# Fetching 46 weight tiles in pairs: 23 transfers of 2 MB in place of 46 of 1 MB

### What does this kernel compute?

```python
def enc(W1, b1, g, be, W2, b2):          # x: (1024, 2048), W1, W2: (2048, 2048)
    h = gelu(_ln(x @ W1.T + b1, g, be))
    return (h @ W2.T + b2).reshape(Bsz, 4, 512)
sr = enc(er_W1, ..., er_W2, er_b2)       # four products with 16 MB of weights each
si = enc(ei_W1, ..., ei_W2, ei_b2)
# q, k, v, o projections (512 x 512), 8-head attention over 4 tokens, a rotation by
# int_Wr, int_Wi for each token, weights by cos(phase) * strength, a measurement,
# layer norm and gelu: z (1024, 512)
h = relu(concat([z, r_x], axis=1) @ W_top1 + b_top1)
y = relu(h @ W_top2 + b_top2) @ W_top3   # (1024, 1)
```

### What was edited?

Stream tiles 8 to 53 (the second half of ER1, all of EI1 and ER2, and the first six tiles of EI2) are fetched two at a time. The host puts two neighbouring tiles side by side, so that a partition's row is 16 KB, and one transfer of 2 MB writes two neighbouring slots once the second of them is free. Both tiles of a pair wait for one semaphore, `pair_in`. The splitting, the matmuls and the other tiles stay as they were.

```diff
+PAIRED = range(8, 3 * KT + EI2_BEFORE_Q)
...
+        pair_in = [sem(f"pair_in{i}") for i in range(RING // 2)]
...
         def landed(s):
-            i, earlier = place(s)
-            return raw_in[i], 16 * (earlier + 1)
+            i = place(s)[0]
+            if s in PAIRED:
+                return pair_in[i // 2], 16 * sum(place(x)[0] == i for x in range(PAIRED[0], s + 1))
+            return raw_in[i], 16 * sum(place(x)[0] == i and x not in PAIRED for x in range(s + 1))
...
-                for s in range(RING, SPLIT):
+                for s in range(RING, PAIRED[0]):
+                    load(s)
+                for s in PAIRED[::2]:
+
+                    sp.wait_ge(*used(before(s + 1)))
+                    i = place(s)[0]
+                    sp.dma_start(raw[:, i:i + 2, :], io["w_pairs"][(s - PAIRED[0]) // 2].rearrange(
+                        "p (t f) -> p t f", t=2)).then_inc(landed(s)[0], 16)
+                for s in range(PAIRED[-1] + 1, SPLIT):
                     load(s)
...
+    pairs = [np.concatenate(stream[s:s + 2], axis=1) for s in PAIRED[::2]]
-    shared = {"w_stream": np.stack(stream), "w_top2": wide(v["W_top2"]), "const": const,
+    shared = {"w_stream": np.stack(stream), "w_pairs": np.stack(pairs), "w_top2": wide(v["W_top2"]), "const": const,
```

### Where does the old version spend its time?

One profiled execution on the slowest core, in us unless ns is written; L12 is line 12 of the kernel. 1 busy time (PEld: TensorE's weight loads), 2 busy tenths in 40 slices (PEclk: granted clock), 3 DMA queues, 4 the chain that ended last, 5 costly groups with the idle time before them and its releaser, 6 DMA issues. The chain is left out here.

```text
span 412.0 us, 5180 instructions; the slowest of 8 cores (404.4 to 412.0 us)
## 1 busy us (share of the span) xinstructions
PE 389.5 (95%) x2163; PEld 316.5 (77%) x2163; DVE 301.1 (73%) x281; ACT 271.6 (66%) x291; POOL 11.3 (3%) x20
## 2 busy tenths in 40 slices
PE   2887999999999999899999999999999999999997
PEld 1555888676676767587888788788888899999987
DVE  3378778867889569679655779745989758899650
ACT  4465556899757897578855698767497685343323
POOL 5200000000000000000000000003000000000000
PEclk9996999999999999899999999999999999999999
DMA  8999999999999999999679963062215239891000
GB/s 210 307 333 324 328 329 325 326 329 328 331 329 327 321 325 329 323 288 297 225 226 318 346 232 103 2 204 61 86 61 205 102 109 334 273 288 70 2 2 0
DMA packets 14601, 95.33 MB, mean 231 GB/s; under 512 B 1752, under 2 KB 1753, under 8 KB 3442
## 3 DMA queue, kind: packets, MB, share of 16 engines
q1 hardware_dynamic: 14354, 94.90, 70.5%
q0 software_dynamic: 224, 0.10, 0.3%
HBM read 95.00 MB, written 0.00 MB: 231 GB/s over the span
## 5 line engine op out<-in xcount | busy, mean ns | idle before, releaser
L672 DVE TENSOR_TENSOR w_lo<-raw,w_hi 128x2048 fp32r<-128x2048 f32 x78 | 178.0, 2291 | 58.9 <-ACT w_hi L391 58.6
L391 ACT ACTIVATE w_hi<-raw 128x2048 fp32r<-128x2048 f32 x78 | 149.4, 1922 | 63.5 <-DMA raw<-w_stream 63.2
L1102 PE MATMUL ps<-w_lo,x_hi 128*128 128x512 f32 x124 | 36.4, 416 | 5.0 <-DVE w_lo L672 5.0
L1097 PE MATMUL ps<-w_hi,x_hi 128*128 128x512 f32 x124 | 36.3, 416 | 3.1 <-ACT w_hi L391 3.1
L1097 PE MATMUL ps<-w_hi,h_hi 128*128 128x512 f32 x128 | 35.9, 403 | 2.3 <-ACT w_hi L391 2.3
L1102 PE MATMUL ps<-w_lo,h_hi 128*128 128x512 f32 x128 | 36.0, 403 | 1.6 <-DVE w_lo L672 1.5
L1099 PE MATMUL ps<-w_hi,h_lo 128*128 128x512 f32 x128 | 35.1, 397 | 0.0
L1102 PEld LDWEIGHTS ps<-w_lo,x_hi 128*128 128x128 f32 x124 | 23.1, 196 | 15.3 <-DVE w_lo L672 11.0
L1099 PE MATMUL ps<-w_hi,x_lo 128*128 128x512 f32 x124 | 34.8, 404 | 0.0
L1097 PEld LDWEIGHTS ps<-w_hi,x_hi 128*128 128x128 f32 x124 | 23.4, 197 | 11.8 <-ACT w_hi L391 6.1
L1102 PEld LDWEIGHTS ps<-w_lo,h_hi 128*128 128x128 f32 x128 | 23.3, 190 | 10.7 <-DVE w_lo L672 6.4
(11 more groups left out here) (195 smaller groups left out, 612.2 us busy)
## 6 DMA issues: line engine op xcount, KB each, us to landing
raw<-w_stream SPq DMA_DIRECT2D x78, 1024.0 KB, 12.8
head_top_x<-w_stream SPq DMA_DIRECT2D x4, 1024.0 KB, 9.5
head_meas<-w_stream SPq DMA_DIRECT2D x2, 1024.0 KB, 10.1
x_raw<-xT SPq DMA_DIRECT2D x4, 256.0 KB, 13.6
raw<-w_stream SPq DMA_DIRECT2D x4, 256.0 KB, 5.9
extra_raw<-w_stream SPq DMA_DIRECT2D x1, 1024.0 KB, 4.8
head_x<-xT SPq DMA_DIRECT2D x1, 1024.0 KB, 7.2
head_post<-w_stream SPq DMA_DIRECT2D x1, 1024.0 KB, 9.3
```

Source lines behind the costliest of these rows:

```text
L391: act.activation(w_tile(s)[0], raw_tile(s), ACT.Identity).then_inc(hi_done, 1)
L672: dve.tensor_tensor(lo, raw_tile(s), hi.bitcast(F32), ALU.subtract).then_inc(lo_done, 1)
L1097: pe.matmul(ps[:, base + j, :], hi[:, k, :], wh[:, j * BANK:(j + 1) * BANK], start=False, stop=False)
L1102: last = pe.matmul(ps[:, base + j, :], hi[:, k, :], wl[:, j * BANK:(j + 1) * BANK], start=False, stop=k == KT - 1)
```

### How fast was the old version?

| | before |
|---|---|
| time, median of 3 runs | 410.16 us (408.76 to 417.38) |
| the profiled execution | 413.93 us |
| its span, slowest core (all: 404.4 to 412.0) | 412.0 us |
| PE busy | 389.5 us (95%) |
| VectorE (DVE) busy | 301.1 us (73%) |
| ScalarE (ACT) busy | 271.6 us (66%) |
| packets, MB, mean rate of the DMA | 14601, 95.33 MB, 231 GB/s |
| landing of a weight tile, median from issue | 12.8 us |

### What was expected?

The prediction took weight transfers to bound the kernel from 30 to 180 us. It summed 410.2 - 2 (rate) + 2.7 (one tile of delay) + 2 (ring slack) = 413 us, range 404 to 421.

### What happened to the run time?

New time over old: 1.0251, so slower.

The kernel became slower: 421.68 us median of 10 runs (417.76 to 454.51) against 411.97 us for the kernel before in 10 runs beside it (408.76 to 419.36). The ratio is 1.0251, with a 95% interval of 1.0199 to 1.0303: it is slower beyond doubt, and whether by more than 2% stays just open. The profiled execution took 420.39 us; the spans of its cores are 409.2 to 418.5 us. On one chip of the experiments most cores of the kernel before showed a granted clock of 0.92, so the three kernels that ran there are compared by the mean span of their cores at full clock and not by the ratios of times (0.986 and 1.002 on record for two of them), and all other ratios leave out slow executions.

The account below looks back on a forecast made before the run.

Parts of the forecast that it names:

- What bounds the stretch, and that its delay reaches the end: From 30 to 180 us weight transfers bound the kernel; from 180 us TensorE is busy, so delay reaches the end.
- The gain in rate: Over 46 tiles, 147 us: half as many rows and completions win 0 to 4%, middle 1.5%: minus 2 us.
- One tile of delay behind the last pair: At the last pair: splitting waits until both tiles land, leaving TensorE one tile more to do: plus 2.7 us, once.
- The slack of the ring: Ring of pairs: some 15 of 19.2 us taken, 2 to 4 left; turns cost 0 to 6, middle 2 us.
- The rival: From 30 to 180 us: 16 KB rows raise the rate 7% or more, some 10 us less: 402 us; chance 0.12.

### Why was the prediction wrong?

The forecast was no change by 2%: 413 us, range 404 to 421, an addition of 2.7 us to 410.2 us. Measured were 421.68 us and a loss of 2.5%, some 10 us; the kernel before itself took 411.97 us beside it. The main cause is that pairing takes the slack out of the ring of six slots, the time left between the release of a slot and the moment at which its next data must begin to move. A pair is fetched late and released late, too little is queued, and the mean rate of the weight stream from 40 to 160 us falls from 330.8 to 314.5 GB/s, 7.6 us over 46 tiles. With the ring held to four tiles of 1 MB, and no pair in it, the rate fell to 311.5 GB/s and the kernel took 1.0328 of the time before.

- **What bounds the stretch, and that its delay reaches the end** (the prediction: from 30 to 180 us the transfers bound the kernel, and from then on TensorE carries every delay to the end). Right. The first projection began 6.8 us later and the mean core ended 6.9 us later.

- **The gain in rate** (minus 2 us, up to 4% of 147 us, from longer rows and fewer completions). It didn't come. With 2 MB transfers of 8 KB rows the kernel took 1.0264 of the time before, with 16 KB rows 1.0251, and both intervals are about half a per cent wide to either side. Both kernels have lost the slack of the ring, so no run shows what such transfers would bring in a ring that keeps it. The Trainium skill, in "DMA: Bandwidth & Descriptors", section "Bandwidth", advises batching transfers to 1 MiB or more and lists, for transfers issued from GpSimd on one core alone, 341 GB/s at 1 MB and 425 GB/s at 16 MB. No run here shows a gain beyond 1 MB: with 2 MB transfers the stream ran at 312 to 315 GB/s. The Trainium skill, in "DMA: Bandwidth & Descriptors", section "Where 436 GB/s comes from", puts the limit of one core at its memory at about 358 GB/s, half of what a stack of memory gives to its two cores. The trace agrees so far, as the highest fortieth of a span on any page of the profile was 356 GB/s.

- **One tile of delay behind the last pair** (plus 2.7 us). Not far off in size: where both tiles of a pair waited for each other but each was started as early as before, the kernel took 1.0042 of the time before, 1.7 us. That these 1.7 us arise behind the last pair isn't shown.

- **The slack of the ring** ("I put 0 to 6 us in all, middle 2"). This is the step that failed, by size. The prediction counted some 15 us of a round of 19.2 us as taken and held the 2 to 4 us left to be enough, but for the turns between two matrices. With each tile in its own transfer, starting the first tile of a pair only when the second slot is free costs 0.25%, letting both tiles wait for one another 0.42%, and both together 1.94%: 1.27%, or 5.2 us, arise only from the combination. In the change itself it is 2.51 less 0.67, 1.84% or 7.6 us, with whatever one transfer of 2 MB costs by itself. The time for which a pair holds its slots after landing was forecast rightly where nothing disturbs it, 8.3 us from the first split to the release, but it is 10.0 us at a turn, where the layer norm stands between the two splits. A sum from these times, an estimate: what is left of a round of the ring after transfer, neighbour's wait and use is about 10 us before (19.2 less 3.2 less 5.5 to 6.5), 6.3 to 7.3 with the late start alone or the joint landing alone (3.2 more), and 2.8 to 4.5 in pairs (19.2 less 6.4 less 8.3 to 10.0). A ring cut to four tiles has 3.1 to 4.1 us left (12.8 less 3.2 less 5.5 to 6.5). The medians from issue to landing on the page of each slowest core, less the transfer itself, stand in much the same order: 9.6 us before, 7.7 with the late start, 6.7 with the joint landing, 5.2 for the pairs of the change and 4.4 in the ring of four. So in this kernel the rate begins to suffer somewhere between 6.3 and 4.5 us, and the 2 to 4 us of the prediction were already too few. It also took the slack as a threshold that only the turns could cross: with pairs away from the turns only, cores at full clock still took 1.3% longer, and ahead of the first turn, from 46 to 76 us, the rate in the change was 320 GB/s against 332 before.

- **The rival** (16 KB rows raise the rate by 7% or more, 402 us). Excluded: the rate fell, and in this ring the longer rows changed nothing that can be seen.

What stays open: why one transfer of 2 MB costs somewhat more than two of 1 MB that start and land together (1.0264 against 1.0194, with overlapping intervals; in the mean core 1.9 us, 0.6 to 3.3), why the costs of the pairs at and away from the turns add up to more than that of all pairs, and why the slowest core falls further behind the mean.

### What carries over to other kernels?

In a stream bound by its transfers, count what is left of a round of the buffers between the release of one and the time at which its next data must start to move, at the worst place and not only in the steady stretch; here about 10 us and 6 to 7 us cost at most 0.4%, and some 3 to 4.5 us cost 2 to 3%. Merging two transfers coarsens both ends of a buffer's life, its start and its landing; either alone was nearly free here, both together were not. With six slots of 1 MB, 16 KB rows and 2 MB transfers brought no rate over rows of 8 KB, so that the coarser grain had nothing to pay it back.

### What did the runs show of the hardware?

A thin transfer queue hardly shows in the DMA's busy share: in the kernels that lost time the share at the turns fell only to 0.95 to 0.99, while the rate fell from 330 to 303 to 314 GB/s (means of eight cores). In the change, from 76 to 106 us, the share was 0.97 and the rate 303, against 1.00 and 330 before: of the 8% lost, some 3% is idle time of the DMA engines, and the rest is packets that take longer per byte. That is there with 1 MB transfers and 8 KB rows as well, in the ring of four tiles (0.96 and 305). Why packets take longer there, no run here tells. So the rate, and not the share, is the number to look at.
